# One gram product per batch element instead of one per two, in a recommendation-model tower

## The edit

The stationary operand becomes the 32 slots of one batch element instead of 59 columns of two, and the moving operand its own 27 columns instead of 54. A quad takes four products instead of two, and each of them writes only the wanted diagonal block. A bank then holds sixteen quads (16 x 27 = 432 columns), so a tile takes two fills instead of four. The 27x27 blocks of a fill now lie packed in all four quarters, with the five unused slots as zeros, and each engine copies one half of the partitions, 64x432, in one instruction: four copies a tile instead of sixteen of 27x216.

```diff
-WIDTH = 2
-STATIONARY = (WIDTH - 1) * SLOTS + VECS
-PER_FILL = 8
+WIDTH = 1
+STATIONARY = SLOTS
+PER_FILL = 16
 FILLS = QUADS // PER_FILL
...
-        def keep_gram(eng, copy, t, quadrants, kept):
+        def keep_gram(eng, copy, t, half, kept):
 
             for n in range(FILLS):
                 eng.wait_ge(gram_full, t * FILLS + n + 1)
                 if n == 0 and t > 0:
 
                     eng.wait_ge(dots_ready, t)
-                for j in quadrants[n % 2]:
-                    src = gram[n % 2][32 * j:32 * j + VECS, 0:PER_FILL * WIDTH * VECS]
-                    src = src.rearrange("p (q e v) -> p q e v", e=WIDTH, v=VECS)[:, :, j % WIDTH, :]
-                    last = copy(blocks[32 * j:32 * j + VECS, n * PER_FILL:(n + 1) * PER_FILL, :], src)
-                last.then_inc(kept, 1)
-
-        ACT_QUADRANTS = ((0, 1), (0, 1, 2))
-        DVE_QUADRANTS = ((2, 3), (3,))
+                part = slice(half * (P // 2), (half + 1) * (P // 2))
+                copy(blocks[part, n * PER_FILL:(n + 1) * PER_FILL, :],
+                     gram[n % 2][part, 0:PER_FILL * VECS].rearrange("p (q v) -> p q v", v=VECS)).then_inc(kept, 1)
+
+        ACT_HALF, DVE_HALF = 0, 1
...
-                keep_gram(act, nc.scalar.copy, t, ACT_QUADRANTS, gram_kept_act)
+                keep_gram(act, nc.scalar.copy, t, ACT_HALF, gram_kept_act)
...
-                keep_gram(dve, nc.vector.tensor_copy, t, DVE_QUADRANTS, gram_kept_dve)
+                keep_gram(dve, nc.vector.tensor_copy, t, DVE_HALF, gram_kept_dve)
```

More of the change, by code:

```diff
@@ L473, in first_slot @@
                 keep_ended(0, GAP_D)
-                keep_gram(act, nc.scalar.copy, 0, ACT_QUADRANTS, gram_kept_act)
+                keep_gram(act, nc.scalar.copy, 0, ACT_HALF, gram_kept_act)
                 keep_held(0, GAP_B, GAP_C, GAP_D)
```

## The computation

```python
e  = jnp.stack([tbl_f[ids[:, f]] for f in range(26)], axis=1)   # 2048 x 26 x 128
sd = jnp.einsum('bfd,bd->bf', e, dense)
ss = jnp.einsum('bfd,bgd->bfg', e, e)[:, iu, ju]                # pairs f < g
h  = jnp.concatenate([dense, sd, ss, dense], axis=1)
h  = jnp.maximum(h @ W_top1 + b_top1, 0.0)                      # 607 x 512
h  = jnp.maximum(h @ W_top2 + b_top2, 0.0)                      # 512 x 256
y  = h @ W_top3
```

## The kernel as it stood

| | before |
|---|---|
| time, median of 3 (lowest to highest) | 415.45 us (414.87 to 416.08) |
| profiled execution: its time, its span | 413.78 us, 412.0 us |
| mean granted TensorE clock | 0.967 |
| PE busy | 356.2 us (86%) |
| PEld busy | 341.7 us (83%) |
| DVE busy | 302.2 us (73%) |
| ACT busy | 175.5 us (43%) |
| POOL busy | 266.6 us (65%) |

### One profiled run, no edit

How to read it: one execution, slowest core, us unless ns; L and a number is a source line. 1 busy time by engine, 2 the same in 40 slices (tenths; PEclk the granted TensorE clock), 3 DMA queues, 4 the chain that set the end, 5 groups by cost and what they waited for, 6 DMA issues and landing times.

```text
span 412.0 us, 10695 instructions
## 1 busy us (share of the span) xinstructions
PE 356.2 (86%) x4290; PEld 341.7 (83%) x4290; DVE 302.2 (73%) x826; ACT 175.5 (43%) x443; POOL 266.6 (65%) x274
## 2 busy tenths in 40 slices
PE   0767186869899999999899999999999999999867
PEld 0666176868898999999899999998999999898856
DVE  3897357837878979887888968888898879874250
ACT  1352053444354445353534445444445353454551
POOL 5777737767557676777777775767776757667000
PEclk9999778898999999999999999999999999999997
DMA  6999616545434252325443443335242433312000
GB/s 139 236 224 248 136 27 141 127 114 75 95 65 78 77 89 56 84 64 106 78 88 74 88 101 59 84 69 104 71 100 56 103 72 82 81 27 53 15 2 1
DMA packets 25157, 36.97 MB, mean 90 GB/s; under 512 B 6515, under 2 KB 18931, under 8 KB 25108
## 3 DMA queue, kind: packets, MB, share of 16 engines
q1 hardware_dynamic: 16468, 18.58, 23.2%
q0 software_dynamic: 8640, 17.71, 17.4%
HBM read 36.26 MB, written 0.01 MB: 88 GB/s over the span
## 4 chain that ended last, share of the span: by engine, by line
PE 54%; DVE 21%; DMA 9%; issue 7%; SPq 5%; ACT 4%; DVEq 0%
PE picked L657 18%; DVE onehot L562 17%; PE gram L713 11%; PE pre L669 8%; PE small L680 6%; PE turned L694 5%; DMA idb<-in_picked_ids 5%; PE pre L666 3%; DMA vecs<-in_table 3%; DVE blocks L298 2%; ACT blocks L298 1%; PE small L726 1%; SPq L360 1%; DMA staged<-in_table 1%; ACT parts L397 1%
## 5 line engine op out<-in xcount | busy, mean ns | idle before, releaser
L387 POOL DMA_INDIRECT rows<-in_table,idx x270 | 266.3, 986 | 114.8 <-issue 71.3
L657 PE MATMUL picked<-onehot,parts 125*128 125x256 f32 x1268 | 171.6, 292 | 23.8 <-DVE parts L549 17.6
L657 PEld LDWEIGHTS picked<-onehot,parts 125*128 125x128 f32 x1268 | 160.8, 197 | 25.5 <-issue 18.6
L562 DVE TENSOR_SCALAR onehot<-idb,rowid_small 125x256 fp32r<-125x256 int32 x384 | 117.7, 380 | 30.7 <-DMA idb<-in_picked_ids 21.0
L713 PE MATMUL gram<-vecs 128*59 128x54 f32 x2048 | 64.4, 222 | 20.6 <-DVE blocks L298 16.8
L713 PEld LDWEIGHTS gram<-vecs 128*59 128x59 f32 x2048 | 60.5, 137 | 25.0 <-issue 15.2
L562 DVE TENSOR_SCALAR onehot<-idb,rowid_large 125x256 fp32r<-125x256 int32 x250 | 76.5, 380 | 4.2 <-PE picked L657 4.2
L298 ACT COPY blocks<-gram 27x216 f32<-27x216 f32 x160 | 52.7, 329 | 52.7 <-PE gram L713 47.8
L406 ACT COPY vecs<-turned 128x512 f32<-128x512 f32 (+2 forms) x82 | 42.5, 570 | 67.1 <-PE turned L694 67.1
L298 DVE COPY blocks<-gram 27x216 f32<-27x216 f32 x96 | 36.1, 385 | 29.1 <-PE gram L713 27.0
L669 PE MATMUL pre<-pairs,w1p 117*128 117x128 f32 x360 | 50.0, 275 | 0.0
(11 more groups left out here) (48 smaller groups left out, 126.6 us busy)
## 6 DMA issues: line engine op xcount, KB each, us to landing
idb<-in_picked_ids SPq DMA_DIRECT2D x35, 256.0 KB
rows<-in_table,idx POOLq DMA_INDIRECT x270
vecs<-in_table SPq DMA_DIRECT2D x6, 448.0 KB
staged<-in_table SPq DMA_DIRECT2D x4, 560.0 KB
dense_rows<-in_dense SPq DMA_DIRECT2D x16, 64.0 KB
w1p<-in_w_pairs SPq DMA_DIRECT2D x1, 702.0 KB
late<-in_w_dense SPq DMA_DIRECT2D x1, 512.0 KB, 11.4
w2s<-in_w SPq DMA_DIRECT2D x1, 512.0 KB
```

Source lines behind the costliest of these rows:

```text
L387: pool.indirect_dma_start(rows[:, n % ROW_BUFFERS, :], None, tables[f], bass.IndirectOffsetOnAxis(ap=idx[:, t, f:f + 1], axis=0),).then_in ...
L562: last = nc.vector.tensor_scalar(onehot[u % UNIT_BUFFERS][:, c, :], idb[n % IDS_BUFFERS][0:ROWS_PER_PART, i % 2, :], rowid[i][:, at:at + 1 ...
L657: last = nc.tensor.matmul(dst, parts[i][:, c, a, :], onehot[u % UNIT_BUFFERS][:, c % half, :], start=(c == 0 and a == 0), stop=(c == PARTS ...
```

## Timing with the edit

The edit cost 6.2% of the run time.

| | before | after |
|---|---|---|
| time, median (lowest to highest) | 415.16 us (414.24 to 416.08) | 443.11 us (436.84 to 450.53) |
| ratio after / before | | 1.0623 (95% interval 1.051 to 1.0736) |
| profiled execution: time, span | 413.78 us, 412.0 us | 450.53 us, 448.7 us |
| mean granted TensorE clock | 0.967 | 0.913 |

The change costs 28 us by the medians, close to the 29 us of the prediction. The profiled execution after is a slow one, 7 us above the median, so its idle times lie at the upper end, and the ratio is that of the other three; in all four the granted clock is between 0.911 and 0.929.

What follows compares the result with a forecast made beforehand. TensorE was taken to bound the kernel where the change acts: grams plus 1.8 to 2.6 us, less 0.3 us of tail, about 1.8 us a tile, 29 us in all. Forecast 444 us, between 425 and 456 us 8 times in 10.

Steps and rivals of the forecast that it cites:

- the 29 us of the prediction: Whole kernel: grams longer by 1.8 to 2.6 us, less 0.3 us of tail, about 1.8 us a tile, times 16.
- the grams stand in series: Grams on TensorE: VectorE can neither fold nor build further one-hot matrices before they end; about 4.6 us a tile before.
- the step between products: Gram instructions, 128 to 256 a tile: halved columns shorten their step little, from 28 ns to 25 to 28 ns.
- Its way to that side: Grams: step follows loaded columns, 256 x 16 ns is 4.1 us, waits vanish, kernel near 407 us; faster by over 0.3%: 0.11.
- the shorter tail that the forecast counts: Between last gram and fold, 1.14 us in the sampled tile: shortens by about 0.3 us.
- the 6.4 to 7.2 us forecast: Grams of one tile after the change, without a wait, at 25 to 28 ns for each of 256 gram instructions.
- 1.8 to 2.6 more than 4.6 were forecast: Grams of one tile: 6.4 to 7.2 us after against about 4.6 us before, so plus 1.8 to 2.6 us.
- the copies are hidden: Gram copies on ScalarE and VectorE: four longer ones may cost each engine about 1.1 us a tile, most of that hidden.
- the waits for the copies: Inside the grams: the third and fourth fills' waits are removed; 0.66 us in the sampled tile.

## Looking back

### Why the time came out right and its reason wrong

**The main cause.** The changed kernel took 443.1 us instead of 415.2 because its grams (the products of a tile's vectors with each other) are 512 TensorE instructions in one run (256 products with a load each), executed faster than instructions arrive. TensorE stopped inside the grams for 0.8 to 4.4 us at a time after the start-up: 46.5 us of idle time that no semaphore ended (the profile calls it issue), where the kernel before had 1.7; 36.5 of it from the second tile on. Every one of the 19 stops of over 0.7 us fell on the 193rd to 195th instruction of a block of 256, instructions came in packets of 16 KB, 50 of them instead of 34, and every stop ended 1.2 to 1.7 us after such a packet had landed. With ten slow one-hot products moved from ahead of the grams to their middle the kernel took 423.1 us (the kernel before, on that chip, 412.8), with 23.5 us of such idle time; with half the gram products left out, 375.1 us and 7.7 us.

The Trainium skill, "Runtime: NRT & Kernel Launch", section "Instruction fetch mechanics", says that instructions are refilled in 16 KiB blocks of 256 and that this is hidden because the sequencer issues more slowly than they arrive. The first half agrees with the trace, 16 KB a packet. The second does not hold here: in these grams a load with its product took 10 to 14 ns, and the refill was not hidden.

**What the 37 us of the two traces are made of.** The traces are of executions with spans of 412.0 and 448.7 us, 36.7 us apart. From the second tile on the grams, each from the start of its first product to that of its last, sum to 64.7 us before and 89.3 us after, 24.6 us more. That is 39.8 us of stops (17 of them), less the waits for copies inside the grams (10.6 us before, none of over 0.7 us after), and less 4.6 us because the products themselves, twice as many, sum to 49.5 us instead of 54.1. The network's layer 1 behind the grams of the second to the fourteenth tile, up to the next work, takes 62.1 us instead of 46.7, another 15.4 us. All the rest together is 3.3 us shorter.

**The second part: the clock.** In 11 of the 15 tiles from the second on, a stretch at 1.2 GHz instead of 2.4 begins in the stop or within 1.2 us of its end; in the other four, with stops of 1.3 to 1.7 us, none does. By the mean granted clock, half-clock time is 2 x (1 - 0.913) x 448.7 = 78 us of the profiled execution, against 2 x (1 - 0.967) x 412.0 = 27 us before. Layer 1 stands right behind the grams and pays: it took 3.6 us in every tile before and 3.6 to 6.3 us after, and its two groups of products were busy for 61.9 + 31.3 us instead of 50.0 + 24.6. It is the stops and not the narrow products: with half the products, just as narrow, the clock was 0.963 and the larger group took 50.1 us; with the slow products in the middle of the grams it was 0.959. Nor does it need narrow products: the kernel before with layer 1 moved in among its grams waits 49 us for ScalarE's packing of the dot products and has 0.91.

**Right: the grams stand in series.** The prediction took every microsecond of grams to lengthen the kernel. Their 24.6 us more are the larger part of the difference of the two traces. With half the products left out the grams took some 2.15 us a tile instead of the 4.3 us of the kernel before, and the kernel 39 us less than that one.

**Wrong: the step between products.** The prediction held it at 25 to 28 ns, on the ground that a load with its product has a cost that does not shrink with its columns. In the trace 57 loads go in 0.59 us and 77 in 1.10 us, 10 to 14 ns, and with half the products left out 128 of them took 2.15 us without a stop, 17 ns each. Without its stops a tile's grams took 49.5 / 15 = 3.3 us instead of 4.3 before, which by itself would make the kernel faster; the prediction gave a faster kernel 0.11. Its way to that side, a step of 16 ns by the loaded columns and 407 us, was nearer to the measured step than its forecast was (its sum leaves out the shorter tail that the forecast counts); that the step follows the columns was not tested. The Trainium skill, "TensorE: Matmul & The Clock Gate", section "Wait — 56ns, not 53.3ns?", states a floor of about 25 ns between starts; this trace goes below it, and the measurement decides.

**Missed: the stops and the clock.** The prediction had neither. Stops made up for the step: grams with them average 89.3 / 15 = 6.0 us a tile, near the 6.4 to 7.2 us forecast, and 1.6 us more than the 4.3 us of before, where 1.8 to 2.6 more than 4.6 were forecast (4.6 was about one tile's, 4.3 is the mean); the half clock in layer 1 added the 15.4 us. The sum of 29 us came out by luck, because errors cancelled; the number is right, the mechanism is not.

**Right: the copies are hidden but for their tail and their waits.** The prediction gave the tail from the last gram product to the fold (VectorE's transposes of the copied grams) 0.3 us less, and had the waits for the copies vanish. ScalarE's copies went from 52.7 to 16.4 us and VectorE's from 36.1 to 19.4, and the tail over the fifteen tiles from 1.14 to 0.72 us in the mean, 0.4 us less. The waits, 10.6 us inside the grams from the second tile on, went as forecast.

**What stays open.** The account above is of two traces 36.7 us apart; for the 28 us between the medians there is none. Stops and half clock were not separated: the nearest to stops with a full clock is the run with ten products moved into the grams, which had 23.5 us of issue, a clock of 0.959 and a time 10 us above the kernel before. Long stops are those where the packet of instructions starts late, after the stop has begun; why it starts late in some tiles is not settled. What the change would give with no stops was not measured in the kernel's own order. With layer 1 moved from behind the grams to their middle the changed kernel took 464.5 us and the kernel before 479.7, so there the change is worth 15 us, copies included.

### What to carry to other kernels

Before cutting matmuls into smaller ones, count the instructions of the longest run and the time that they take: 512 instructions in some 3.5 us ran dry here, 256 in 2.15 us with other work around them did not, and two runs of 256 with 1.2 us of slow work between them still did, for about half as long. An idle time of TensorE that no semaphore ends, at a fixed place of its blocks of 256 instructions, is instruction supply; slow work inside the run helps, if it isn't what covers another engine's path. A time that comes out as forecast proves no mechanism: the step between instructions in the trace is the first thing to check.

### What the hardware showed that I had not expected

- Products of 32 by 27 columns in the four quarters step by 10 to 14 ns with their loads, where 59 by 54 in two halves took 28 ns.
- TensorE's instructions come in packets of 16 KB, 256 each; in the grams every stop of over 0.7 us is at the 193rd to 195th of a block, and ends 1.2 to 1.7 us after a packet has landed.
- Short stops can be paid twice: after one of 3.2 us the granted clock was 0.51 for 3.4 us, and six products took 1.45 us instead of 0.83.
- Moving 3.6 us of layer 1 from behind the grams to their middle cost the kernel before 66 us, by a wait of 49 us for the pack and a lower clock (0.91 instead of 0.967).
